# Two expert layers: who splits weights and activations, and how the results table is laid out

### What does this kernel compute?

```python
# layer 0: 8 experts, hidden size 1024, ReLU, biases, own layer norm before the router
# layer 1: 8 experts, hidden size 512, exact GELU, and a shared expert for all tokens
probs = softmax(xt @ Wg); topv, topi = top_k(probs, 2)      # two experts a token
h = act(einsum('td,edf->tef', xt, Wu)); y = einsum('tef,efd->ted', h, Wd)
moe = einsum('ted,te->td', y, cw)                            # cw: weights of the two choices
x = layernorm(x + moe [+ shared])
```

### What was edited?

With 4 chunks (layer 1) VectorE makes the weight lows of chunks 0 and 3 in place of 0 and 2; with 8 chunks (layer 0) those of 0 and 4 in place of 0, 3 and 6. GpSimd makes the others. The high of the hidden chunks 1 and 3 (layer 1) or 1 and 5 (layer 0) is written by ScalarE, right behind the activation; VectorE still makes every low. The load of the down weights waits for all lows of VectorE too. The results table has a token's two rows side by side, so that one transfer of a group reads 8 rows in a row for each partition, and VectorE adds both choices of every group; the pair sums of GpSimd are gone.

```diff
-    on_dve = lambda c: c % 2 == 0 if FT == 4 else c % 3 == 0
+    on_dve = lambda c: c in (0, 3) if FT == 4 else c in (0, 4)
+    high_on_act = lambda ft: ft % 4 in (1, 3) if FT == 4 else ft % 4 == 1
+    HIGHS_ACT = sum(map(high_on_act, range(FT)))
...
                     sp.wait_ge(w_low_pool, (n + 1) * POOL_LOWS)
+                    sp.wait_ge(w_low_dve, (n + 1) * DVE_LOWS)
                     sp.dma_start(w2[:, wb, :, :], w_down[bass.ds(e, 1)].rearrange("a p f d -> p (a f) d")).then_inc(w_loaded[wb], 16)
-                    sp.wait_ge(w_low_dve, (n + 1) * DVE_LOWS)
...
-                    for k in range(2):
-                        sp.dma_start(fin[k][:, t, :], by_tile(results[k * T:(k + 1) * T, :])[:, t, :]).then_inc(s_fin[k][g], 16)
+                    sp.dma_start(fin_of(g), results[0:2 * T, :].rearrange("(p t n) d -> p t n d", t=TT, n=2)[:, t]).then_inc(s_fin[g], 16)
...
-                nc.gpsimd.iota(tail[:, :, 0], [[128, TT]], base=1, channel_multiplier=1, allow_small_or_imprecise_dtypes=True).then_inc(s_gconst, 1)
+                nc.gpsimd.iota(tail[:, :, 0], [[2, TT]], base=1, channel_multiplier=2 * TT, allow_small_or_imprecise_dtypes=True).then_inc(s_gconst, 1)
...
-                for g in range(1, GROUPS, 2):
-                    t = slice(g * GROUP, (g + 1) * GROUP)
-                    for k in range(2):
-                        pool.wait_ge(s_fin[k][g], 16)
-                    nc.gpsimd.tensor_tensor(fin[0][:, t, :], fin[0][:, t, :], fin[1][:, t, :], ALU.add).then_inc(s_paired, 1)
...
+                    if high_on_act(ft):
+                        n = j * FT + ft
+                        act_e.wait_ge(h_act, n + 1)
+                        act_e.wait_ge(h_used, n + 2 + FT - RING)
+                        if b_up is not None:
+                            act_e.wait_ge(bias_ready, j + 1)
+                            nc.scalar.activation(hs[0][:, ft % RING, :], ps_hid[ft % RING], ACT.Identity, bias=nb1[:, wb, ft:ft + 1]).then_inc(h_high_act, 1)
+                        else:
+                            nc.scalar.copy(hs[0][:, ft % RING, :], ps_hid[ft % RING]).then_inc(h_high_act, 1)
...
-                    dve.wait_ge(h_act, n + 1)
-                    dve.wait_ge(h_used, n + 2 + FT - RING)
+                    on_act = sum(high_on_act(f) for f in range(ft + 1))
+                    if high_on_act(ft):
+                        dve.wait_ge(h_high_act, j * HIGHS_ACT + on_act)
+                    else:
+                        dve.wait_ge(h_act, n + 1)
+                        dve.wait_ge(h_used, n + 2 + FT - RING)
...
-                    if g % 2 == 1:
-                        dve.wait_ge(s_paired, g // 2 + 1)
-                    else:
-                        dve.wait_ge(s_fin[0][g], 16)
-                        link(nc.vector.tensor_tensor(x[:, t, :], x[:, t, :], fin[0][:, t, :], ALU.add))
-                        dve.wait_ge(s_fin[1][g], 16)
-                    link(nc.vector.tensor_tensor(x[:, t, :], x[:, t, :], fin[1 - g % 2][:, t, :], ALU.add))
+                    dve.wait_ge(s_fin[g], 16)
+                    for n in range(2):
+                        link(nc.vector.tensor_tensor(x[:, t, :], x[:, t, :], fin_of(g)[:, :, n, :], ALU.add))
```

More of the change, by code:

```diff
@@ L791, in moe_layer @@
         b1 = sb("b1", [128, 2, FT])
-        rb1 = sb("rb1", [128, 2, FT])
+        nb1 = sb("nb1", [128, 2, FT])
         hs = [sb(f"hs{h}", [128, RING, SLOTS], fp32r) for h in range(2)]
@@ L801, in moe_layer @@
         yrow = sb("yrow", [128, 2, 2, D])
-        fin = [sb(f"fin{n}", [128, TT, D]) for n in range(2)] if shared else [w1[:].rearrange("p b k f -> p (b k f)").rearrange("p (t d) -> p t d", d=D),
-                                                                                w2[:].rearrange("p b f d -> p (b f) d")]
+        if shared:
+            fin = sb("fin", [128, TT, 2, D])
+            fin_of = lambda g: fin[:, g * GROUP:(g + 1) * GROUP]
+        else:
+            fin_in = [w1[:].rearrange("p b k f -> p (b k f)").rearrange("p (t n d) -> p t n d", n=2, d=D), w2[:].rearrange("p b f d -> p (b f) d").rearrange("p (t n) d -> p t n d", n=2)]
+            fin_of = lambda g: fin_in[g // 2][:, g % 2 * GROUP:(g % 2 + 1) * GROUP]
         CT_RING = 4
@@ L848, in moe_layer @@
         w_high = sem("w_high"); w_low_pool = sem("w_low_pool"); w_low_dve = sem("w_low_dve"); bias_ready = sem("bias_ready")
-        h_raw = sem("h_raw"); h_act = sem("h_act"); h_high = sem("h_high"); h_split = sem("h_split"); h_used = sem("h_used")
+        h_raw = sem("h_raw"); h_act = sem("h_act"); h_high = sem("h_high"); h_high_act = sem("h_high_act"); h_split = sem("h_split"); h_used = sem("h_used")
         y_copied = sem("y_copied")
         s_tail = sem("s_tail"); tails_in = sem("tails_in"); s_pool = sem("s_pool"); weighted = sem("weighted"); landed = [sem(f"landed{b}") for b in range(2)]
-        s_fin = [[sem(f"s_fin{k}{g}") for g in range(GROUPS)] for k in range(2)]; s_paired = sem("s_paired"); s_sum = sem("s_sum"); s_shift = sem("s_shift"); s_norm = sem("s_norm")
+        s_fin = [sem(f"s_fin{g}") for g in range(GROUPS)]; s_sum = sem("s_sum"); s_shift = sem("s_shift"); s_norm = sem("s_norm")
         s_rows = sem("s_rows"); s_out = sem("s_out")
@@ L971, in destinations @@
                     link(nc.gpsimd.tensor_tensor(first[:], first[:], w_first, ALU.mult))
-                    nc.gpsimd.tensor_scalar(second[:], second[:], float(T), -1.0, ALU.mult, ALU.add)
+                    nc.gpsimd.tensor_scalar(second[:], second[:], -1.0, None, ALU.add)
                     nc.gpsimd.tensor_tensor(row_w[:], row_w[:], first[:], ALU.add).then_inc(weighted, 1)
@@ L1218, in split_hidden @@
                         dve.wait_ge(w_loaded[wb], (half + 1) * 48)
-                        nc.vector.tensor_scalar(rb1[:, wb, :], b1[:, wb, :], 0.0, None, ALU.max).then_inc(bias_ready, 1)
+                        nc.vector.tensor_scalar(nb1[:, wb, :], b1[:, wb, :], -1.0, 0.0, ALU.mult, ALU.min).then_inc(bias_ready, 1)
                         dve.wait_ge(bias_ready, j + 1)
-                    dve.wait_ge(h_act, n + 1)
-                    dve.wait_ge(h_used, n + 2 + FT - RING)
+                    on_act = sum(high_on_act(f) for f in range(ft + 1))
+                    if high_on_act(ft):
+                        dve.wait_ge(h_high_act, j * HIGHS_ACT + on_act)
+                    else:
+                        dve.wait_ge(h_act, n + 1)
+                        dve.wait_ge(h_used, n + 2 + FT - RING)
+                        if b_up is not None:
+                            nc.vector.tensor_scalar(hs[0][:, r, :], ps_hid[r], nb1[:, wb, ft:ft + 1], None, ALU.add).then_inc(h_high, 1)
+                        else:
+                            nc.vector.tensor_copy(hs[0][:, r, :], ps_hid[r]).then_inc(h_high, 1)
+                        dve.wait_ge(h_high, j * (FT - HIGHS_ACT) + ft + 1 - on_act)
                     if b_up is not None:
[L1224 to L1227, removed]
-                    else:
-                        nc.vector.tensor_copy(hs[0][:, r, :], ps_hid[r]).then_inc(h_high, 1)
-                        dve.wait_ge(h_high, n + 1)
+                        nc.vector.scalar_tensor_tensor(hs[1][:, r, :], ps_hid[r], nb1[:, wb, ft:ft + 1], hs[0][:, r, :], ALU.add, ALU.subtract).then_inc(h_split, 1)
+                    else:
                         nc.vector.tensor_tensor(hs[1][:, r, :], ps_hid[r], hs[0][:, r, :], ALU.subtract).then_inc(h_split, 1)
@@ L2008, in decoder @@
     slots = [nc.dram_tensor(f"slots{n}", (rows, D + 4), fp32).ap() for n in range(2)]
-    results = [nc.dram_tensor(f"results{n}", (3 * T + rows, D), fp32).ap() for n in range(2)]
+    results = [nc.dram_tensor(f"results{n}", (2 * T + 2 + rows, D), fp32).ap() for n in range(2)]
     flat = lambda t: t.rearrange("a s d -> (a s) d")
```

### What does the profiler show before the change?

How to read it: one execution, slowest core, us unless ns; L and a number is a source line. 1 busy time by engine, 2 the same in 40 slices (tenths; PEclk the granted TensorE clock), 3 DMA queues, 4 the chain that set the end, 5 groups by cost and what they waited for, 6 DMA issues and landing times. The chain is left out here.

```text
span 1714.5 us, 28683 instructions
## 1 busy us (share of the span) xinstructions
PE 1421.3 (83%) x9650; PEld 1165.5 (68%) x9650; DVE 1205.3 (70%) x2582; ACT 975.1 (57%) x2336; POOL 937.6 (55%) x922
## 2 busy tenths in 40 slices
PE   4678999999999998656999999169898965989990
PEld 3566777777777776646999999035555534988880
DVE  3566766666666665645999999579889953667774
ACT  3666565565556554204777776257777833356662
POOL 3786554444444444074777776138767741646662
PEclk9889999999999999577999999579999985999995
DMA  4100000000007400356565653354333400356654
GB/s 135 38 26 7 26 8 7 2 8 7 8 1 181 114 1 1 129 207 192 198 234 198 232 200 130 112 177 155 122 138 118 141 19 28 132 158 226 227 189 165
DMA packets 94750, 188.34 MB, mean 110 GB/s; under 512 B 25672, under 2 KB 66576, under 8 KB 87184
## 3 DMA queue, kind: packets, MB, share of 16 engines
q1 hardware_dynamic: 87120, 165.93, 29.1%
q0 software_dynamic: 7488, 20.59, 3.3%
HBM read 151.31 MB, written 35.18 MB: 109 GB/s over the span
## 5 line engine op out<-in xcount | busy, mean ns | idle before, releaser
L301 POOL TENSOR_TENSOR a_pexp<-a_pexp,a_rsum 128x384 f32<-128x384 f32 (+1 forms) x320 | 245.8, 786 | 282.6 <-DVE a_rsum L502 282.6
L1348 PE MATMUL m_ps<-m_xT,m_w1s 128*128 128x256 f32 x1848 | 280.3, 289 | 18.1 <-DVE m_w1s L835 14.5
L394 ACT ACTIVATE a_pexp<-a_ps,a_nmax 128x384 f32<-128x384 f32 (+1 forms) x320 | 180.9, 566 | 175.0 <-DVE a_nmax L498 174.8
L1366 PE MATMUL m_ps<-m_w2s,m_hs 128*128 128x256 f32 x1848 | 271.5, 283 | 8.8 <-DVE m_hs L1226 8.8
L1348 PEld LDWEIGHTS m_ps<-m_xT,m_w1s 128*128 128x128 f32 x1848 | 246.4, 193 | 22.9 <-DVE m_w1s L835 19.0
L1366 PEld LDWEIGHTS m_ps<-m_w2s,m_hs 128*128 128x128 f32 x1848 | 240.4, 189 | 12.3 <-issue 8.6
L835 POOL TENSOR_TENSOR m_w2s<-m_w,m_w2s 128x512 fp32r<-128x512 f32 x112 | 148.2, 1330 | 103.9 <-ACT m_w2s L1032 102.5
L498 DVE TENSOR_REDUCE a_nmax<-a_ps 128x1 f32<-128x384 f32 (+1 forms) x320 | 153.8, 522 | 69.5 <-PE a_ps L592 68.4
L1586 POOL TENSOR_TENSOR s_hc<-s_h,s_bc_rows 128x1024 f32<-128x1024 f32 x64 | 151.0, 2361 | 80.3 <-DVE s_h L1828 77.2
L1828 DVE TENSOR_TENSOR_SCAN s_h<-s_dps,s_inp 128x512 f32<-128x512 f32 x128 | 148.9, 1205 | 0.0
L608 PE MATMUL a_ps<-a_ident,a_pexp 128*128 128x128 f32 x896 | 145.6, 275 | 3.4 <-ACT a_pT L255 3.0
(11 more groups left out here) (320 smaller groups left out, 3280.8 us busy)
## 6 DMA issues: line engine op xcount, KB each, us to landing
s_bc_rows<-s_bc_table SPq DMA_DIRECT2D x64, 512.0 KB, 3.5
m_w<-in_down SPq DMA_DIRECT2D x31, 1024.0 KB, 7.9
m_w<-in_up SPq DMA_DIRECT2D x23, 1024.0 KB
m_w<-in_up SPq DMA_DIRECT2D x24, 512.0 KB
m_w<-in_down SPq DMA_DIRECT2D x24, 512.0 KB
slots<-a_zero SPq DMA_DIRECT2D x2, 5980.0 KB, 37.9
m_xrow<-slots SPq DMA_DIRECT2D x46, 256.0 KB, 3.4
m_w<-results SPq DMA_DIRECT2D x8, 512.0 KB, 7.6
```

The costliest lines, as they stand in the source:

```text
L301: nc.gpsimd.tensor_tensor(pexp[:, r, 0:n], pexp[:, r, 0:n], rsum[:, r:r + 1].to_broadcast([128, n]), ALU.mult).then_inc(normed, 1)
L394: nc.scalar.activation(pexp[:, r, 0:n], ps_s[score_bank(u)][:, 0:n], ACT.Exp, bias=nmax[:, r:r + 1], accum_out=sums[:, r:r + 1]).then_inc( ...
L1348: last = nc.tensor.matmul(ps_hid[ft % RING], w1s[wb][wp][:, k, ft * 128:(ft + 1) * 128], xT[:, j % 2, xp, k, :], start=(k == 0 and wp == 0 ...
L1366: last = nc.tensor.matmul(ps_y[j % 2][:, s, :], hs[hp][:, ft % RING, s * 128:(s + 1) * 128], w2s[wb][wp][:, ft, :], start=(ft == 0 and s = ...
```

### What were the times without the change?

| | before |
|---|---|
| median of three runs | 1715.4 us (1713.43 to 1718.32) |
| profiled execution | 1716.26 us, span 1714.5 us |
| busy: PE, DVE | 1421.3 us (83%), 1205.3 us (70%) |
| busy: ACT, POOL | 975.1 us (57%), 937.6 us (55%) |
| granted TensorE clock, mean | 0.92 |
| matmuls, expert up / down (L1348 / L1366) | 280.3 us / 271.5 us busy |

### What was predicted before the run?

TensorE was taken as nearly always busy in both expert layers, so only its waits and the two tails could be won: 10 + 5 + 6 = 21 us, less 2 us for jitter, giving 1696 us, range 1686 to 1708.

### Did it help?

The edit saved 1.4% of the run time.

The kernel after takes 1693.55 us (median of four runs, 1689.1 to 1694.74) against 1716.86 us (1713.43 to 1718.87): a ratio of 0.9862, interval 0.9836 to 0.9887. The profiled execution has a span of 1691.3 us in place of 1714.5 us. Four stretches of the two traces hold the difference.

| profiled execution, us | layer 0 loop | layer 0 tail | layer 1 routed loop | layer 1 tail |
|---|---|---|---|---|
| before | 297.2 | 29.7 | 177.7 | 30.4 |
| after | 286.7 | 28.1 | 168.5 | 28.1 |
| difference | -10.5 | -1.6 | -9.2 | -2.3 |

What follows compares the result with a forecast made beforehand.

Steps and rivals of the forecast that it cites:

- the low of chunk 2: Layer 1: given to GpSimd, it ends near 1650.66 instead of 1651.08; some 0.44 us a tile, 22 tiles, 10 us.
- The feared way to the other side: Routed tiles: later weight highs and GpSimd lows, TensorE waits 0.7 us more in each of 45; about 1740 us; slower 0.05.
- 5 us forecast: Layer 0: gain counted from TensorE's 8.8 us of waiting for VectorE's hidden splits.
- a low and two highs less: Layer 0, each tile: VectorE loses one low of three and two highs of eight and has slack again.
- 6 us forecast: Two tails: 5.4 us of waits and lengthening go, 2.5 us of sums come; 3 us a tail, 6 us for two.
- 3.36 us wait for GpSimd's pair sum: Each tail: VectorE's wait of 3.36 us for GpSimd's pair sum, claimed to go with the change.
- 2 us held back for jitter: Whole kernel: 2 us taken off the summed gain of 21 us for jitter.

### Why was the prediction right, and where its sizes were off?

**The outcome.** Forecast were 1696 us and a range of 1686 to 1708; 1693.55 us were measured, 23.3 us less than before (1716.86). The main cause is that TensorE hardly waits for VectorE any more in the two expert loops: by the profiles the loops got shorter by 10.5 us in layer 0, where a weight low of VectorE no longer meets two of GpSimd's in a row, and by 9.2 us in layer 1, where the low that TensorE waited for now comes earlier from GpSimd. The two tails add 3.9 us.

**Layer 1 was read rightly.** The prediction gave the low of chunk 2 to GpSimd, started it right behind its high, and counted 0.44 us a tile, 10 us in all. TensorE's wait for it fell from 14.5 to 5.1 us, 0.66 to 0.22 us a tile, and the loop by 9.2 us. That this is the cause is shown by the parts: with the new split of the lows alone the loop took 169.9 us in place of 177.7, with the highs on ScalarE alone 178.8. The feared way to the other side, that ScalarE's added copies delay the weight highs, shows as 1.1 us at most (178.8 against 177.7); beside the new split it does not show at all, as that loop went on from 169.9 to 168.5 us with the whole change.

**Layer 0 was under-sized: 5 us forecast, 10.5 measured.** The step that was off is the size of TensorE's loss. The prediction took the 8.8 us that the profile gives as TensorE's idle time before the down matmuls and counted 5 of them, without a row for the share. Moreover that figure misses what hides in pipelined matmuls: a group of six is recorded as 0.88 us long and the next follows after 0.72, so by these figures a wait under 0.16 us shows as no idle at all and each longer one is short by some 0.16 us. The distance between the first transposes of successive tiles shows the loss whole: 37.20 us for three tiles before, 35.66 after.

**The mechanism in layer 0 was half seen.** The prediction said that VectorE was short of time and that a low and two highs less give it slack. That holds as far as it goes: either one alone brought the loop from 297.2 to 287.3 or 287.4 us. But the shortage was not VectorE's own work. GpSimd's lows of chunks 5 and 7, made in a row, met VectorE's low of chunk 6, which in two tiles of three then took 2.5 to 3.6 us in place of 0.68. That low is the one which the change gives to GpSimd. With GpSimd's scatters moved behind its lows, and VectorE's instructions left as they were, the kernel before took 1704.36 us (ratio 0.9945) and its layer 0 loop 286.3 us in the traced execution; three of ten runs came out at 1710.84 to 1718.27 us, which is not explained. With the new split of lows and an added VectorE operation of 0.69 us a tile that reads PSUM, the loop stayed at 287.8 us. With the highs alone the low stayed on VectorE, but started 1.11 us into the first of GpSimd's two lows in place of 0.08 to 0.63, and took 0.76 us. So the change ended a chain of meetings; it did not need to free an engine.

The Trainium skill, page "SBUF — State Buffer", section "Who interferes with whom", states that a VectorE instruction with two inputs in SBUF contends with a GpSimd instruction that reads SBUF, and that one with at most one SBUF input, outside some modes, does not. The trace agrees: the low with both inputs in SBUF went from 0.68 to 2.47 us beside GpSimd's lows, the split of x with one input in PSUM stayed at 0.69 us at the same moment.

**The tails were over-sized: 6 us forecast, 3.9 measured.** VectorE's chain, from its first sum to its last instruction ahead of the final normalisation, got shorter by 3.2 us in layer 1 (24.55 to 21.33 us), about the 3 us counted, and by 2.2 us in layer 0. The prediction read its 3.36 us wait for GpSimd's pair sum in layer 1's tail and took it for both; in layer 0's the delay there is 2.1 us, as a VectorE instruction on four columns, of 0.17 us elsewhere in these tails, took 2.31 us beside that pair sum. The term left out is the start of that chain: a transfer is twice as large, and the first sum begins 4.7 us after the issue of the loads in place of 3.7 (layer 1) and 4.1 (layer 0), which gives 0.6 to 1 us back in each tail. With the tails changed alone the kernel gained 3.9 us.

**What made the total fit.** Too little in layer 0 (5.5 us), too much in the tails (2 us), about 1 us too much in layer 1, and 2 us held back for jitter that did not come: 19.4 us forecast, 23.3 measured. These errors partly cancel, and that the total came within 2.5 us of the forecast is in part luck; the range of 22 us would have held any one of them alone.

### What carries over to other kernels?

Before you move work off a busy engine, split its busy time into its own work and instructions that take longer than their usual time; if the long ones stand beside another engine's, moving one of the two in time can be worth as much as moving work. Here one condition for GpSimd's scatters, on the kernel before, brought a ratio of 0.9945 and, in the traced execution, the whole of layer 0's gain. And read a pipelined engine's loss from the pace of a repeated landmark, not from its idle column; two remedies for the same loss don't add.

### What did the runs show of the hardware that was not expected?

What a meeting of VectorE's low with two GpSimd lows in a row costs depends on when in the first the low starts. At 0.08 to 0.63 us into it, VectorE's low waited for both and ended about 0.56 us after the second (865.83 against 865.20 at the start, 868.30 against 867.74 at the end). At 1.31 us into it, in the kernel before, it took its 0.68 us, and with the highs alone, at 1.11 us into it, 0.76 us; then GpSimd's pair took 3.14 and 3.02 us in place of 2.54.

A start ahead of GpSimd is mostly enough, but not always. In the kernel before, VectorE's low at 800.66, 0.38 us ahead of one of GpSimd's, took 0.68 us and GpSimd's 1.45. In the last meeting there, VectorE's low is recorded 0.54 us ahead of GpSimd's pair and still ends 0.55 us behind it (1066.92 against 1066.37). GpSimd was issuing a scatter when it started:

```profile
1062.84 0.96 POOL L983 DMA_INDIRECT results<-m_yrow,m_row_to  x1 [0.30 <-issue]
...
1063.29 3.63 DVE L835 TENSOR_TENSOR m_w1s<-m_w,m_w1s 128x512 fp32r<-128x512 f32 x1
...
1063.83 2.54 POOL L835 TENSOR_TENSOR m_w2s<-m_w,m_w2s 128x512 fp32r<-128x512 f32 x2
```

The Trainium skill, page "SBUF — State Buffer", section "SBUF: two separate sides", has whichever of the two starts first keep the shared ports for its whole instruction. By the recorded starts the meeting at 800.66 follows that; the last one does not if GpSimd's lows are what counts, nor does one of 3.52 us with the highs alone (at 1052.42, 0.41 us ahead of the pair), where a scatter was being issued too. A scatter with no GpSimd low right behind it did not lengthen VectorE's low: 0.69 us at 897.90 in the kernel after. Whether the scatter decides it is left open; no run here tried it.
